# Picks between tile additions, and rows at fixed places, in the last 26 merge turns of a graph network

**Profiler page.** The page is one execution under the profiler, slowest core; times in us unless marked ns, Lnnn a source line. Parts: engine busy times, 40 slices in busy tenths (PEclk is TensorE's granted clock), DMA queues, the critical chain, the costliest instruction groups (busy, mean ns, idle before and its releaser), DMA issues.

```text
span 1754.9 us, 35406 instructions
## 1 busy us (share of the span) xinstructions
PE 1002.0 (57%) x8654; PEld 680.5 (39%) x8655; DVE 1221.2 (70%) x3317; ACT 264.8 (15%) x639; POOL 1158.3 (66%) x1188
## 2 busy tenths in 40 slices
PE   4688881000233345655665553777777767777776
PEld 2333330000222234444444432555555555556665
DVE  8599997889733357767766755667776777666665
ACT  0000004542211112222222211111111111110000
POOL 7777777777777777777777737777777777730000
PEclk9999996555555566667766765555555555555555
DMA  4263005763233346666666656222222222202222
GB/s 51 65 180 89 13 13 134 208 169 90 35 69 71 67 86 119 118 109 118 116 114 117 112 95 138 49 58 49 49 49 58 49 49 49 58 16 70 74 72 77
DMA packets 471757, 145.68 MB, mean 83 GB/s; under 512 B 312665, under 2 KB 471483, under 8 KB 471728
## 3 DMA queue, kind: packets, MB, share of 16 engines
q1 hardware_dynamic: 399818, 111.69, 27.4%
q0 software_dynamic: 37632, 19.54, 8.6%
q10 hardware_dynamic: 34278, 14.16, 3.0%
HBM read 82.74 MB, written 62.53 MB: 83 GB/s over the span
## 4 chain that ended last, share of the span: by engine, by line
POOL 64%; issue 23%; DVE 5%; DVEq 3%; PE 3%; DMA 1%; ACT 0%; POOLq 0%; SPq 0%; ACTq 0%
POOL edges L513 22%; POOL xs L513 21%; POOL nodes L513 20%; DVE nodes L879 3%; DVEq L879 2%; DVE pick L697 2%; PE bank L1145 1%; PE bank L1160 1%; DMA edges<-in_dst 1%; PE bank L1149 0%; DVEq L697 0%; DMA nodes<-x_and_last_edge,idx 0%; DMA xs<-running_max,idx 0%; ACT nodes L1041 0%; DVE nodes L800 0%
## 5 line engine op out<-in xcount | busy, mean ns | idle before, releaser
L1160 PE MATMUL bank<-edges,pick 128*128 x7056 | 440.0, 194 | 169.8 <-DVE pick L697 75.9
L513 POOL DMA_INDIRECT xs<-running_max,idx x392 | 385.7, 984 | 142.9 <-issue 119.2
L513 POOL DMA_INDIRECT edges<-in_x,edges x392 | 391.2, 998 | 125.6 <-issue 122.5
L1160 PEld LDWEIGHTS bank<-edges,pick 128*128 128x128 bf16 x7056 | 365.7, 106 | 277.6 <-issue 243.1
L513 POOL DMA_INDIRECT nodes<-x_and_last_edge,idx x392 | 379.5, 968 | 124.7 <-issue 124.7
L1145 PE MATMUL bank<-nodes,scr 128*128 128x256 f32 x588 | 246.7, 604 | 321.5 <-DVE nodes L800 321.5
L1145 PEld LDWEIGHTS bank<-nodes,scr 128*128 128x128 f32 x588 | 180.8, 317 | 386.3 <-issue 191.7
L697 DVE TENSOR_SCALAR pick<-node_of,edges 128x512 bf16<-128x512 f16 x592 | 175.3, 360 | 12.8 <-PE bank L1117 2.6
L1117 PE MATMUL bank<-pick,edges 128*128 128x512 bf16 x592 | 154.4, 384 | 37.3 <-DVE pick L697 37.0
L697 DVE TENSOR_SCALAR pick<-node_of,rel 128x512 bf16<-128x512 f16 x588 | 175.7, 360 | 0.0
L1149 PE MATMUL bank<-nodes,scr 128*128 128x256 f32 x196 | 66.7, 471 | 136.1 <-ACT nodes L1041 136.1
(11 more groups left out here) (147 smaller groups left out, 1074.8 us busy)
## 6 DMA issues: line engine op xcount, KB each, us to landing
x_h_gain_of_edge<-nodes SPq DMA_DIRECT2D x147, 128.0 KB, 3.3
scr<-x_h_gain_of_edge SPq DMA_DIRECT2D x49, 384.0 KB
x_and_last_edge<-scr ACTq DMA_DIRECT2D x48, 264.0 KB, 3.0
nodes<-segment_masks SPq DMA_DIRECT2D x98, 128.0 KB
nodes<-in_x SPq DMA_DIRECT2D x48, 256.0 KB
out<-nodes SPq DMA_DIRECT2D x48, 256.0 KB
x_plus_h<-nodes SPq DMA_DIRECT2D x39, 256.0 KB, 3.0
nodes<-x_plus_h SPq DMA_DIRECT2D x39, 256.0 KB, 5.9
```

Source lines behind the costliest of these rows:

```text
L513: pool.indirect_dma_start(rows(k), None, table, bass.IndirectOffsetOnAxis(ap=index[:, c:c + 1], axis=0)).then_inc(landed, 16)
L1160: ins = pe.matmul(into[:, h * D:(h + 1) * D], pick[:, f, q, h * P:(h + 1) * P], rows[:, w * D:(w + 1) * D], start=start and w == 0, stop=w ...
```

**Starting point.**

| what | value |
|---|---|
| median of 3 runs | 1754.4 us (1751.89 to 1754.47) |
| profiled execution | 1756.74 us, its span 1754.9 us |
| VectorE, TensorE, ScalarE busy over the span | 1221.2, 1002.0, 264.8 us |
| from 1572.08 to 1750.86 us (the last turns): span | 178.78 us |
| in it, VectorE, TensorE, ScalarE busy | 107.71, 128.10, 0.00 us |
| in it, granted TensorE clock, DMA share | 0.50, 0.24 |
| ScalarE activation of 128x8, of 128x256 (f32 from PSUM), mean | 215 ns, 720 ns |

**Reference program.**

```python
h = jnp.maximum(_layernorm(x, axis=-1), 0.0)
x = x + _L0_gnn_ref(h, edge_index, edge_attr_32, W1, b1, W2, b2)   # a small network per edge, segment_max
h = jnp.maximum(_layernorm(x, axis=-1), 0.0)
...
msg_sum = jax.ops.segment_sum(h[src], dst, num_segments=n)
deg = jax.ops.segment_sum(jnp.ones_like(dst, dtype=h.dtype), dst, num_segments=n)
x = x + msg_sum / jnp.maximum(deg, 1.0)[:, None]
```

**Change tried.** In the last 26 turns VectorE issues a pick behind each tile addition (addition, pick, addition, pick, ...), where four additions were followed by four picks. The waits of each addition stay. ScalarE, which had no work there, copies the 128x96 bf16 rows of each step from their chunk in `parts` to a fixed place in a new buffer `late_rows`, once TensorE has ended the products of the same half in the turn before; TensorE waits for `rows_ready` and reads the rows there, with no word and no register addresses of its own.

```diff
+        late_rows = sb("late_rows", [P, 2, HALF, 3 * D], BF16)
...
-            def picks(i, f, table, done):
+            def picks(i, f, table, done, before_each=lambda q: None, more=True):
                 for q in range(HALF):
-                    ins = dve.tensor_scalar(pick[:, f, q, :], node_of[:, :], cols(table, i * NB + (f * HALF + q), 1),
-                                            None, ALU.is_equal)
-                ins.then_inc(done[f], 1)
+                    before_each(q)
+                    if more:
+                        ins = dve.tensor_scalar(pick[:, f, q, :], node_of[:, :],
+                                                cols(table, i * NB + (f * HALF + q), 1), None, ALU.is_equal)
+                if more:
+                    ins.then_inc(done[f], 1)
...
-            def add_tiles(t, f, word):
-                dve.wait_ge(sum_ready[f], t + 1)
-                for q in range(HALF):
-                    dve.wait_ge(added, (t - (J - 1)) * NB + (DONE + f * HALF + q))
-                    v = cols(nodes, tile_of(word, t, f * HALF + q, NT) * TW, TW)
-                    dve.tensor_tensor(v, v, sum_ps[f][:, q * TW:(q + 1) * TW], ALU.add).then_inc(added, 1)
...
+            def add_tile(t, f, q, word):
+                if q == 0:
+                    dve.wait_ge(sum_ready[f], t + 1)
+                dve.wait_ge(added, (t - (J - 1)) * NB + (DONE + f * HALF + q))
+                v = cols(nodes, tile_of(word, t, f * HALF + q, NT) * TW, TW)
+                dve.tensor_tensor(v, v, sum_ps[f][:, q * TW:(q + 1) * TW], ALU.add).then_inc(added, 1)
...
+            def late_turn(i, halves=2):
+                word = step_word(dve, i - 1)
+                for f in range(2):
+                    picks(i, f, rel, pick2_ready, lambda q: add_tile(i - 1, f, q, word), f < halves)
...
             with dve.Fori(J, M - 1) as i:
-                for _ in sum_turn(i, add_tiles):
-                    pass
-            for _ in sum_turn(M - 1, add_tiles, halves=1):
-                pass
-            add_tiles(M - 1, 0, step_word(dve, M - 1))
+                late_turn(i)
+            late_turn(M - 1, halves=1)
+            word = step_word(dve, M - 1)
+            for q in range(HALF):
+                add_tile(M - 1, 0, q, word)
...
+            def bring_rows(i, halves=2):
+                word = step_word(act, i)
+                for f in range(halves):
+                    if not (isinstance(i, int) and i == J - 1):
+                        act.wait_ge(sum_ready[f], i)
+                    for q in range(HALF):
+                        ins = act.activation(late_rows[:, f, q, :], cols(parts, chunk_of(word, f * HALF + q) * (3 * D), 3 * D),
+                                             ACT.Copy)
+                    ins.then_inc(rows_ready[f], 1)
+
+            act.wait_ge(parts_ready, J)
+            bring_rows(J - 1)
+            with act.Fori(J, M - 1) as i:
+                bring_rows(i)
+            bring_rows(M - 1, halves=1)
...
             def tile_turn(i, halves=2):
-                word = step_word(pe, i)
                 for f in range(halves):
                     if isinstance(i, int) and i == J - 1:
                         pe.wait_ge(added, DONE - 1 + f)
                     else:
                         pe.wait_ge(added, (i - J) * NB + (DONE + (f + 1) * HALF))
-                    if isinstance(i, int) and i == J - 1 and f == 0:
-                        pe.wait_ge(parts_ready, J)
+                    pe.wait_ge(rows_ready[f], i - (J - 2))
                     pe.wait_ge(pick2_ready[f], i + 1)
                     for q in range(HALF):
-                        ins = pair(sum_ps[f][:, q * TW:(q + 1) * TW], f, q, chunk_rows(word, f * HALF + q), True, True)
+                        ins = pair(sum_ps[f][:, q * TW:(q + 1) * TW], f, q, late_rows[:, f, q, :], True, True)
                     ins.then_inc(sum_ready[f], 1)
```

More of the change, by code:

```diff
@@ L265, in gnn_kernel @@
         pick2_ready, sum_ready, added = sems("pick2_ready"), sems("sum_ready"), sem("added")
-        out_stored = sem("out_stored")
+        rows_ready, out_stored = sems("rows_ready"), sem("out_stored")
         pool_held, sp_held = sem("pool_held"), sem("sp_held")
@@ L872, in add_window, with sum_turn @@
                 dve.tensor_tensor(v, v, sum_ps[f][:, :], ALU.add).then_inc(added, 1)
-            def add_tiles(t, f, word):
-                dve.wait_ge(sum_ready[f], t + 1)
-                for q in range(HALF):
-                    dve.wait_ge(added, (t - (J - 1)) * NB + (DONE + f * HALF + q))
-                    v = cols(nodes, tile_of(word, t, f * HALF + q, NT) * TW, TW)
-                    dve.tensor_tensor(v, v, sum_ps[f][:, q * TW:(q + 1) * TW], ALU.add).then_inc(added, 1)
-            def sum_turn(i, add=add_window, halves=2):
+            def add_tile(t, f, q, word):
[4 more added lines that the diff above has]
+                dve.tensor_tensor(v, v, sum_ps[f][:, q * TW:(q + 1) * TW], ALU.add).then_inc(added, 1)
+            def sum_turn(i):
                 word = None if isinstance(i, int) and i == 0 else step_word(dve, i - 1)
@@ L884, in sum_turn @@
                     if word is not None:
-                        add(i - 1, f, word)
-                    if f < halves:
-                        picks(i, f, rel, pick2_ready)
+                        add_window(i - 1, f, word)
+                    picks(i, f, rel, pick2_ready)
                     yield
+            def late_turn(i, halves=2):
+                word = step_word(dve, i - 1)
+                for f in range(2):
+                    picks(i, f, rel, pick2_ready, lambda q: add_tile(i - 1, f, q, word), f < halves)
             def third_part(j):
```

**After the run.** The edit saved 1.6% of the run time.

The kernel went from 1754.43 us to 1726.46 us, medians of four runs each: a ratio of 0.9839 (95% interval 0.9819 to 0.9859), 28 us less. The profiled execution took 1727.84 us, its span 1726.0 us.

The account below looks back on a forecast made before the run. VectorE's queue was taken to bound the last 26 turns, coupled with the loop through TensorE: 6.0 us a turn, gaining 1.1 us over 24 to 25 turns, about 26 us, less about 1 us: 1729 us, between 1720 and 1742.

Parts of the forecast that it names:

- The main cause: Last 26 merge turns: VectorE's queue sets the pace; picks of 0.28 us fit into 0.36 us idle between additions.
- The turn: A steady turn of the last 26 falls from 7.09 us to 6.0 us.
- seven steps of 0.67: VectorE's queue in one turn: seven steps of about 0.67 us each, part of 5.8 us a turn.
- a boundary of 1.1 us: VectorE between two turns: about 1.1 us, as word load of 0.32 us and loop have one pick to hide behind.
- both loops are coupled: VectorE's 5.8 us and the TensorE way's 5.7 to 5.8 us depend on each other, so 6.0 us a turn.
- The round trip through TensorE: First addition over picks and a 2.55 us burst to the next addition: 5.7 to 5.8 us, as close as VectorE.
- The start of the late part: First rows, which ScalarE must copy before the products can begin: a loss of about 1 us.
- ScalarE off the path: ScalarE's four copies of a half, 0.3 to 0.4 us each, done in about 2 us, before VectorE's 2.8 us.
- The total: Whole kernel: 1729 us, between 1720 and 1742; chance of faster 0.90, within 0.2% 0.05, slower 0.05.

**Why the prediction was right, and where its steps missed.**

**The main cause, right.** The prediction said that VectorE sets the pace of the last 26 turns. It does: it waited 0.36 us between two dependent additions while the wait and the addresses of the next one were worked out, and the picks now run in that time. With the picks moved alone, and the rows still read from `parts`, the late part (from the last addition of four tiles at once to the last tile addition) fell from 182.62 to 159.51 us, 23.1 of the 26.1 us of the whole change, and the kernel took 1730.83 us against 1754.43 before. With fixed rows alone it took 1753.33 us, a ratio of 0.9994 (0.9977 to 1.0012). The prediction took 0.28 us for a pick, which is the spacing of picks in a row of four; alone between two additions it runs 0.35 us, and the gap of 0.36 us still holds it.

The Trainium skill, Perfetto Trace Analysis, section "DVE / Act Engine Instruction", describes these engines as a sequencer that hands an instruction on and is then free to decode the next. The trace agrees for picks: a pick runs from 1696.28 to 1696.63 while register work (0.04 us at 1696.52, 0.09 us at 1696.60) goes on for the addition at 1696.74, and additions stay 0.66 us apart with or without a pick between.

**The turn: 6.0 us predicted, 6.11 measured.** VectorE alone was counted as seven steps of 0.67 and a boundary of 1.1 us, 5.8 us. The steps nearly held: six of 0.65 to 0.67 us and one of 0.77, together 4.73 us for 4.69. The boundary was sized too small: 1.38 us. I took the word load of 0.32 us and the usual gap, and left out the 0.23 us behind the loop's branch and the loop's own register work, which lay unseen under four picks before. With the picks of half 1 put back behind its additions, the turn was 6.50 us: half 0 gives 0.59 us, half 1 only 0.41 us, because four picks had covered that boundary. I had gone from 5.8 to 6.0 us because both loops are coupled. That addend came near the measured turn by luck: VectorE alone makes the 6.11 us, and TensorE waits for it.

**The round trip through TensorE: wrong for this kernel.** I said that the way from additions over picks and products to the next additions came as close as VectorE's own loop, at 5.7 to 5.8 us, and kept the burst at 2.55 us. I hadn't seen what fixed addresses do to TensorE: the burst fell to 1.46 us, and TensorE idles 1.84 and 1.37 us ahead of each burst. (The idle time of 0.93 us that I put behind the old burst stands ahead of it; behind it are 1.07 us.) With the rows still addressed by registers there was a second loop, but not this one: TensorE's own queue, with two bursts in 5.27 us and 0.89 us of loop, word load and addresses, takes 6.15 us a turn, and its burst starts 0.55 us after the last pick that it needs. The short burst therefore gave room, and with picks between it brought 3.0 us (159.51 to 156.53): 1.7 us at the start of the late part, 1.0 us in 22 steady turns, and 0.3 us at the end.

**The start of the late part: wrong sign.** I charged 1 us for the first copies. It gained 1.72 us: from the last addition of four tiles to the first tile addition 3.37 us before, 1.65 us after, and the same 1.65 us with fixed rows alone. ScalarE copied the first rows while TensorE still worked on the turn before, and the first burst could begin 0.35 us ahead of the last addition of four tiles instead of 0.22 us behind it, and was 1.1 us shorter.

**ScalarE off the path: right, and the copies cheaper.** Estimated at 0.3 to 0.4 us each, they took 0.283 us, four in 1.01 us, and were ready 3.4 us before their burst. With the copies left out the late part was 156.51 us, against 156.53.

**The total.** 1729 us predicted, 1726.46 measured. That it came so close is in part luck, since two misses worked against each other. From the first tile addition on, the late part gained 24.4 us where 26 were predicted, and the start was 2.7 us better (a gain of 1.7 where I charged 1.0): 26.1 us in all for a predicted 25. About 2 us of the measured difference lie outside the late part, within the scatter of its beginning between traces (1565.83 to 1570.42 us).

**What to carry to other kernels.**

Where dependent instructions with register addresses leave an engine idle between them, independent work of the same engine can fill the gaps; here picks of 0.35 us fitted into gaps of 0.36 us for nothing. Before counting on all of that work as gain, look at what it covered where it stood: here 2.28 us of picks a turn were moved and 0.98 us were gained, since loop, word load and addresses came out from under them. An engine's shorter burst brings nothing to a turn while another engine sets the pace (7.10 us with fixed rows alone, 7.09 before), yet here it kept TensorE's own turn of 6.15 us out of the way of VectorE's 6.11.

**What the runs showed of the hardware.**

A burst of 48 products (128x128 weights, 32 columns) took 2.53 to 2.60 us with the rows' address in registers, and 1.44 to 1.46 us with fixed addresses, at the same granted clock of 0.50 (1.2 GHz). Less the 0.19 us of the last product and over 47 steps, a product starts every 50 to 51 ns in the one and every 27 ns in the other. That it isn't the buffer was shown by reading fixed columns of the old one: 1.46 us. By one line, the kernel before shows for three bursts, 144 products, these register operations on the queue that feeds TensorE; the changed kernel's view of its line has none:

```profile
L1160 PEldq FUSED_REGOPS  x36: 46/46/59, 1700.0 to 1709.2; - x36
L1160 PEldq ALU_OP  x21: 36/36/36, 1700.4 to 1708.8; - x21
```

(Columns: nanoseconds, least, median and most.) That is 36 x 46 + 21 x 36 ns = 2.4 us for three bursts, 0.8 us a burst, beside the 1.1 us that went away. Whether they hold up the products for all of that time wasn't shown, nor what the other 0.3 us are.

The Trainium skill, TensorE: Matmul & The Clock Gate, section "Back-to-back issue gap", gives N / 1.2 ns as the gap of a single matmul at the lower clock, which would be an estimated 27 ns for 32 columns. The trace agrees with fixed addresses, 27 ns from start to start, though the weights are loaded anew for each product; with registers the 50 to 51 ns are nearly twice that.
